# Four stacked graph layers on one core: isolated-node iterations placed in the weighting stage and the neighbour passes, source rows gathered while counting, a one-hot product for the last logits

### Which function is being tuned?

```python
x = layernorm(x + L0(x, ...))   # attention over edges; k, v from x[src], q from x[dst], e from (msg, cos(rel_t)) @ W_e; + x @ W_skip
x = layernorm(x + L1(x, ...))   # three convolutions, sum over neighbours of h[src] * deg_out[src]**-0.5, * deg_in[dst]**-0.5, @ W + b
x = layernorm(x + L2(x, ...))   # twice: h = leaky(mean of (h[src] + e) @ W1.T + (h @ W3.T if isolated else h @ W2.T))
x = layernorm(x + L3(x, ...))   # a = leaky_relu([h[src], h[dst], e @ w_edge.T] @ w_attn.T); softmax over the edges of dst
def _layernorm(x, axis=-1, eps=1e-05):
    return (x - mean(x)) / sqrt(var(x) + eps)
```

### Which lines change?

The diff is long; its core is below.

- Counting: GpSimd gathers x at the sources while the counting runs, and stores the rows; the row scatter loads them and scatters one row of 264 floats (message, x at the source, record), with 5 buffers where it had 3.
- Messages: only 4 gathers per group remain, and x at the source arrives with the message rows. The value is made by adding one product with W_v - W_k to the key's sum in PSUM, where it had three products.
- Weights are loaded during the row scatter and prepared inside the message stage.
- Weighting and the 49 edge iterations of the dense stage share one loop of 59 steps. The multiplication by attention and two further operations go to GpSimd, and three scalings to ScalarE.
- The 98 node iterations are spread over the five passes (25, 24, 18, 21 and 12%), between the steps of each pass. Most of the dense and pass PSUM tiles go from two banks to one.
- A source without a row reads one of 128 shared rows, where it read one of 8. The sum flags are loaded per group, not once.
- The last logits: a one-hot matrix per tile, a 128x196 product per tile, and a masked sum on VectorE, in place of the 196 gathers.

```diff
+                            pool.indirect_dma_start(
+                                out=xs0[:, h, k, :], out_offset=None, in_=a["x"][:, :],
+                                in_offset=bass.IndirectOffsetOnAxis(ap=node_i[:, 1, t:t + 1], axis=0),
+                                bounds_check=N - 1, oob_is_err=False).then_inc(xs0_in[h].sem, 16)
...
-            BUF = 3
+            BUF = 5
...
+                        sp.dma_start(row[:, h, :, D:2 * D], rows_of(xs0_d, g)).then_inc(rows_in[h].sem, 16)
                         sp.dma_start(row[0:FULL_P, h, :, 0:D], msg_v[:, g * K:(g + 1) * K, :]).then_inc(rows_in[h].sem, 16)
...
-                        for c, to in ((0, xs), (1, xd)):
-                            for k in range(K):
-                                t = n * K + k
-                                pool.indirect_dma_start(
-                                    out=to[:, s, k, :], out_offset=None, in_=a["x"][:, :],
+                        for k in range(K):
+                            t = n * K + k
+                            pool.indirect_dma_start(
+                                out=xd[:, s, k, :], out_offset=None, in_=a["x"][:, :],
...
-                            pe.matmul(v_ps[:, :], w_v[:, :], xs_t[:, n % 3, :], start=True, stop=False)
-                            pe.matmul(v_ps[:, :], w_e1[:, :], msg_t[:, n % 3, :], start=False, stop=False)
-                            pe.matmul(v_ps[:, :], w_e2[:, :], cos_t[:, n % 2, :], start=False, stop=True).then_inc(made_v.sem, 1)
...
+                            pe.matmul(kv_ps[n % 2][:, :], w_vk[:, :], xs_t[:, n % 4, :], start=False, stop=True, skip_group_check=True).then_inc(made_v.sem, 1)
...
+        nt_ps, nm_ps, gt_ps, nu_ps = (bank(dense, f"{name}_ps") for name in ("nt", "nm", "gt", "nu"))
...
-                nx_ps, ny_ps = bank(ps, "nx_ps"), bank(ps, "ny_ps")
-                nm_ps = [bank(ps, f"nm_ps{s}") for s in range(2)]
-                gt_ps = [bank(ps, f"gt_ps{s}") for s in range(2)]
-                nu_ps = [bank(ps, f"nu_ps{s}") for s in range(2)]
...
+                    for it in range(DENSE_G):
+                        weigh_dve(dve, it)
                         dense_dve(dve, it)
...
+            elif GROUPS <= g < NG:
...
+                for k in range(K):
+                    made = dve.scalar_tensor_tensor(y2[:, g % 6, k, :], nm_ps[:, chunk(k)], inv_n[:, now, 0, k:k + 1], b3_mid[:, k, :], ALU.mult, ALU.add)
+                made.then_inc(y2n_ready.sem, 1)
...
+        FILL = [DENSE_G + (DENSE_ALL - DENSE_G) * part // 100 for part in (0, 25, 49, 67, 88, 100)]
+        SC, SM = 6, 4
+        STEPS_C = GROUPS + 8
...
+                        for it in range(STEPS_C):
+                            conv_dve(dve, it)
+                            for d in fill(part, it):
+                                dense_dve(dve, d)
...
+                        pe.matmul(p_ps[t % 4][:, 0:TILES], one_hot[:, (t // K) % 3, chunk(t % K)], attn_in[:, 1, :], start=True, stop=True).then_inc(picks.sem, 1)
...
+                                dve.scalar_tensor_tensor(picked[:, t % 4, :], tile_no[:, :], src_tile[:, t:t + 1], p_ps[t % 4][:, 0:TILES],
+                                                         ALU.is_equal, ALU.mult, accum_out=under[:, t:t + 1]).then_inc(pick_read.sem, 1)
```

More of the change, by code:

```diff
@@ L30 @@
 REC = 8
[L31 removed]
+ROW = 2 * D + REC
 NONE = SLOTS
@@ L291, in graph_kernel @@
                 s.spent(n)
+            for h in range(BX):
+                retire([(xs0_in[h], K * len(range(h, GROUPS, BX))), (xs0_out[h], len(range(h, GROUPS, BX)))])
             total = sb("total", [P, HI], F32, st)
@@ L808, in _ @@
                 def _(sp):
[L809 to L812, removed]
+                    AHEAD = 4
+                    for it in range(-AHEAD, GROUPS + 5):
                         n = it + AHEAD
@@ L902, in _ @@
                     act.wait_ge(consts.sem, consts.at(1))
[L903 to L904 removed]
+                    for it in range(GROUPS + 4):
                         n = it
@@ new lines, in graph_kernel @@
+        spread_n = sb("spread_n", [P, 2, 3, K], F32, dense)
+        inv_n = sb("inv_n", [P, 2, 3, K], F32, dense)
+        inv_2 = sb("inv_2", [P, 4, K], F32, dense)
+        shift_n = sb("shift_n", [P, 2, K], F32, dense)
+        rest = sb("rest_n", [P, K], F32, dense)
+        setup = signal("dense_setup")
+        x_in = [signal(f"x_in{s}", 16) for s in range(XB)]
+        x4_out = [signal(f"x4_out{s}", 16) for s in range(3)]
+        s_out = [signal(f"s_out{s}", 16) for s in range(2)]
+        x2_out = [signal(f"x2_out{s}", 16) for s in range(2)]
@@ new lines, in edge, with nodes_of, y2_done, dense_sp @@
+        def edge(g):
+            return g < GROUPS
+        def nodes_of(table, g):
+            at = min((g - GROUPS) * G, N - G)
+            return table[at:at + G, :].rearrange("(p k) d -> p k d", k=K)
+        def y2_done(engine, g):
+            if edge(g):
+                engine.wait_ge(y2e_ready.sem, y2e_ready.at(g + 1))
+            else:
+                engine.wait_ge(y2n_ready.sem, y2n_ready.at(g - GROUPS + 1))
+        def dense_sp(sp, it):
+            g = it + 3
+            if 0 <= g < NG:
+                if g >= XB:
+                    sp.wait_ge(turned_x.sem, turned_x.at(g - XB + 1))
+                rows = rows_d[g * G:(g + 1) * G, D:2 * D].rearrange("(p k) d -> p k d", k=K) if edge(g) else nodes_of(a["x"], g)
+                sp.dma_start(x_n[:, g % XB, :, :], rows).then_inc(x_in[g % XB].sem, 16)
+            g = it - 3
+            if 0 <= g < GROUPS:
+                sp.wait_ge(x1s_ready.sem, x1s_ready.at(g + 1))
+                sp.dma_start(rows_of(x1s_d, g), x1e[:, g % 2, :, :]).then_inc(s_out[g % 2].sem, 16)
+            g = it - 6
+            if 0 <= g < GROUPS:
+                sp.wait_ge(x2s_ready.sem, x2s_ready.at(g + 1))
+                sp.dma_start(rows_of(x2s_d, g), x2e[:, g % 2, :, :]).then_inc(x2_out[g % 2].sem, 16)
+            g = it - 8
+            if 0 <= g < GROUPS:
+                sp.wait_ge(g1o_ready.sem, g1o_ready.at(g + 1))
+                sp.dma_start(rows_of(g1s_d, g), g1e[:, g % 2, :, :]).then_inc(g1_out[g % 2].sem, 16)
+            g = it - LAG
+            if GROUPS <= g < NG:
+                m = g - GROUPS
+                sp.wait_ge(normed.sem, normed.at(m + 1))
+                if g == NG - 1:
+                    for s in range(3):
+                        sp.wait_ge(x4_out[s].sem, x4_out[s].at(len(range(s, m, 3))))
+                sp.dma_start(nodes_of(out, g), x4_n[:, m % 3, :, :]).then_inc(x4_out[m % 3].sem, 16)
@@ L1550, in _ @@
                     act.wait_ge(setup.sem, setup.at(1))
-                    for it in range(NG + LAG):
+                    for it in range(DENSE_G):
+                        weigh_act(act, it)
                         dense_act(act, it)
@@ L1651, in _ @@
+                        for it in range(-5, STEPS_C):
+                            conv_sp(sp, it)
+                            for d in fill(part, it) if it >= 0 else ():
+                                dense_sp(sp, d)
                         for s in range(3):
@@ new lines, in _ @@
+                def _(act):
+                    for it in range(STEPS_C):
+                        third_act(act, it)
+                        for d in fill(2, it):
+                            dense_act(act, d)
+                @block.vector
+                def _(dve):
+                    for it in range(STEPS_C):
+                        third_dve(dve, it)
+                        for d in fill(2, it):
+                            dense_dve(dve, d)
+            counts = [(s, GROUPS) for s in (prepared, term_ready, turned_c, scanned_c, made_z, u_ready, squared_u, summed_u, spread_ready, rooted, row_ready)]
@@ L1792, in _ @@
                         n = it
                         if n < GROUPS:
+                            all_in(pe, n)
+                            if n >= 1:
+                                pe.wait_ge(own_ready.sem, own_ready.at(n))
+                            if final and n >= 6:
+                                pe.wait_ge(x3_ready.sem, x3_ready.at(n - 5))
+                            for k in range(K):
+                                mm = pe.transpose(o_ps[:, chunk(k)], own[:, n % SM, k, :], ident[:, :])
@@ L1811, in _ @@
-                def _(act):
-                    for it in range(GROUPS + 5):
+                        n = it - 5
+                        if final and 0 <= n < GROUPS:
+                            pe.wait_ge(row_ready.sem, row_ready.at(n + 1))
+                            pe.wait_ge(own_ready.sem, own_ready.at(min(it + 1, GROUPS)))
+                            if it >= GROUPS:
+                                pe.wait_ge(x3_ready.sem, x3_ready.at(n))
+                            for k in range(K):
+                                mm = pe.transpose(o_ps[:, chunk(k)], to[:, n % 3, k, :], ident[:, :])
+                            mm.then_inc(turned_x3.sem, 1)
@@ new lines, in conv_pe @@
```

(8 more changed lines are left out.)

1841 lines of the change are left out of this document (949 added, 892 removed).

### What does the profiler show before the change?

The page is one execution under the profiler, slowest core; times in us unless marked ns, Lnnn a source line. Parts: engine busy times, 40 slices in busy tenths (PEclk is TensorE's granted clock), DMA queues, the critical chain, the costliest instruction groups (busy, mean ns, idle before and its releaser), DMA issues. The chain is left out here.

```text
span 4941.1 us, 55977 instructions
## 1 busy us (share of the span) xinstructions
PE 3221.0 (65%) x14713; PEld 2196.7 (44%) x14713; DVE 2873.1 (58%) x8312; ACT 1778.0 (36%) x4377; POOL 2234.2 (45%) x2170
## 2 busy tenths in 40 slices
PE   5765555188883877878888868788776667720232
PEld 0133233045451655556556545566444657720231
DVE  7975555132323989999999933334564448820342
ACT  0022112044441235557777733334332437720010
POOL 0056666477770000000000067676775767647577
PEclk9977777589996998888898867767556879955555
DMA  0011111355553953332222244598896767710122
GB/s 4 2 39 43 42 41 43 67 167 177 168 163 105 283 185 124 127 119 73 82 82 82 68 127 156 150 167 181 170 178 175 215 197 235 234 32 1 34 82 65
DMA packets 445991, 578.87 MB, mean 117 GB/s; under 512 B 104097, under 2 KB 217395, under 8 KB 445549
## 3 DMA queue, kind: packets, MB, share of 16 engines
q1 hardware_dynamic: 376685, 487.09, 30.6%
q0 software_dynamic: 68992, 88.20, 11.3%
HBM read 370.50 MB, written 233.38 MB: 122 GB/s over the span
## 5 line engine op out<-in xcount | busy, mean ns | idle before, releaser
L1598 POOL DMA_INDIRECT xg_c<-x1d_d,src_row x196 | 217.9, 1112 | 1439.0 <-DMA xg_c<-x1s_d 1384.1
L1598 POOL DMA_INDIRECT xg_c<-r_d,src_row x392 | 415.6, 1060 | 175.8 <-issue 128.0
L446 POOL DMA_INDIRECT row<-table_d,node_i x196 | 198.5, 1013 | 316.7 <-DVEq L471 257.3
L1335 PE MATMUL nm_ps<-b_four,ones 1*128 1x512 f32 x294 | 176.2, 681 | 179.5 <-DVE x_n L1466 177.0
L460 POOL DMA_INDIRECT rows_d<-row,slot_i x196 | 196.6, 1003 | 202.3 <-issue 194.7
L542 PE MATMUL run_ps<-hot_hi,hot_lo 128*128 128x391 bf16 x196 | 85.0, 434 | 271.9 <-DVE hot_hi L483 271.5
L851 POOL DMA_INDIRECT xs<-in_x,ids x196 | 208.6, 1064 | 101.8 <-issue 59.4
L2237 POOL DMA_INDIRECT out<-x_f,out_row x196 | 202.9, 1035 | 100.9 <-issue 57.0
L2125 POOL DMA_INDIRECT under<-za_d,src_row x196 | 195.3, 996 | 111.2 <-issue 62.2
L1598 POOL DMA_INDIRECT xg_c<-x2d_d,src_row x196 | 200.3, 1022 | 99.5 <-issue 54.3
L1598 POOL DMA_INDIRECT xg_c<-g1d_d,src_row x196 | 199.3, 1017 | 89.7 <-issue 56.5
(11 more groups left out here) (406 smaller groups left out, 9433.3 us busy)
## 6 DMA issues: line engine op xcount, KB each, us to landing
x_n<-in_x SPq DMA_DIRECT2D x98, 256.0 KB, 2.9
out<-x_n SPq DMA_DIRECT2D x98, 256.0 KB
m_d<-m_c SPq DMA_DIRECT2D x98, 256.0 KB, 4.7
r_d<-r_c SPq DMA_DIRECT2D x98, 256.0 KB
m_in_c<-m_d SPq DMA_DIRECT2D x98, 256.0 KB
e_c<-rows_d SPq DMA_DIRECT2D x98, 256.0 KB
msg<-rows_d SPq DMA_DIRECT2D x49, 256.0 KB, 4.2
rel_b<-rel_d SPq DMA_DIRECT2D x49, 256.0 KB, 4.7
```

Of the source, the lines that this page charges most:

```text
L446: pool.indirect_dma_start(out=row[:, h, k, D + 5:ROW], out_offset=None, in_=table_d[:, :], in_offset=bass.IndirectOffsetOnAxis(ap=node_i[: ...
L1335: pe.matmul(nm_ps[g % 2][:, :], ones[0:1, :], b_four[0:1, :], start=True, stop=False)
L1598: pool.indirect_dma_start(out=xg[:, s, k, :], out_offset=None, in_=table, in_offset=bass.IndirectOffsetOnAxis(ap=src_row[:, t:t + 1], axis=0),
```

### How fast was the old version?

| what | before |
|---|---|
| time, median of 3 | 4942.18 us |
| the profiled execution's own time | 4942.85 us |
| its span in the trace | 4941.1 us |
| mean granted TensorE clock over the span | 0.772 |
| TensorE busy | 3221.0 us (65%) |
| VectorE busy | 2873.1 us (58%) |
| ScalarE busy | 1778.0 us (36%) |
| GpSimd busy | 2234.2 us (45%) |
| moved by DMA | 578.87 MB |

### What was expected?

No single engine was taken to bound the kernel; each stage has its own limit, with TensorE limiting the merged passes. Terms: 4942 - 270 - 135 + 50 - 30 - 50 - 75 = 4432, stated as 4430 us, range 4230 to 4650.

### Did it help?

Slower: a run takes 14.6% more time than it did.

| what | before | after |
|---|---|---|
| time, median of 8 runs on one chip | 4936.04 us (4922.47 to 4953.35) | 5655.84 us (5650.3 to 5664.38) |
| ratio after / before, 95% interval | | 1.1456 (1.1437 to 1.1474) |
| the profiled execution's own time | 4942.85 us | 5650.4 us |
| mean granted TensorE clock | 0.772 | 0.736 |
| TensorE busy | 3221.0 us (65%) | 3468.7 us (61%) |

The change makes the kernel 14.6% slower. No engine has much more work: TensorE gains 248 us of busy time, while the span gains 708 us (4941.1 to 5648.6). Most of what grows is waiting.

The account below looks back on a forecast made before the run.

Parts of the forecast that it names:

- TensorE becomes the limit of the passes, with 15% on top: 1930 us for 2200: Five passes with node iterations: TensorE's 1689 us plus 15% gives 1930 us where the two took 2200, minus 270.
- weighting with the edge iterations stays at 540 us: Weighting stage: VectorE relieved, ScalarE gains about 4 us per step, single banks chain the engines; about 540 us again, no change.
- The rival: Node and edge steps: single banks make a serial chain, 14 us for each of 147 iterations, near 5050 us; slower 0.06.
- my other terms (-240): Terms outside the passes: messages -135, counting +50, scatter -30, weight loads -50, last logits -75; weighting nothing.
- Messages: Message stage: half of 392 gathers leave, TensorE's 430.86 us sets the pace, about 430 us for 565, minus 135.
- Counting: Counting: gathers moved into it need 261 us from about 30 us on and outlast it, plus 50 us.
- Row scatter: Row scatter: the wider scatter with five buffers saves 30 us.
- Weight loads: Weight loads: they leave the path, saving 50 us.
- Last logits: Last logits: lose a wait of 258.0 us, gain 196 small products at an estimated 1 us each, minus 75.

### Why was the prediction wrong?

**The main cause.** The change made the kernel 14.6% slower, 4936.04 to 5655.84 us, because it turned pipelines into rings: closed chains of waits in which TensorE, ScalarE and VectorE (and in one stage SyncE) take turns instead of working side by side. Three of them were shown by single changes.

- The one whose repair alone gave back most: in the three convolution passes the block that prepares the next group's operand was moved behind the one that reads the last result. With that order alone put back the kernel took 5329.6 us for 5655.84, and the passes with the node iterations 2398 us for 2718. The page "PSUM — Partial Sum Buffer" of the Trainium skill, section "Engine vs sequencer instructions", says that the queues of ScalarE, VectorE and GpSimd are strictly first in, first out, and that products start and complete in program order. The convolution passes agree: in the second one a ready operand waited in VectorE's queue behind the read of the last result, and a step took 8.2 us, where it takes 5.7 with the order put back and the node iterations out of the way.
- In the weighting stage the store of a buffer of edge rows was issued last in SyncE's program order, with only two buffers behind it. Issued one step earlier it made the stage 852 us for 1012 and the kernel 5490.18 us.
- PSUM products of the dense iterations had two banks in turn and have one, so TensorE may write the next one only after ScalarE and VectorE have read the last. With the 98 node iterations in a stage of their own, single banks took 1147 us and two banks for three of the tiles 691 us, the instructions being the same: 456 us. The page "PSUM — Partial Sum Buffer" of the Trainium skill, section "Summary: rules for kernel authors", says that whoever reads PSUM while products run should have TensorE write a different bank, or at least a different quadrant, with semaphores by bank; in this pair the kernel that does so is the one with 691 us. Between the steps of the passes, where the change puts these iterations, other work fills part of such waits, and the price of the single banks was not measured there by itself. What was: with the order put back, passes and node iterations took 2398 us together with single banks, and 691 + 1564 = 2255 us apart with two in the node stage.

**The clock is part of it.** In the ring with single banks TensorE's granted clock was 0.68, with two banks 0.89. The bias product of 1x512 took 1.09 us where the clock was granted in full (2.4 GHz) and 2.07 us where it was granted by half (1.2 GHz). TensorE's busy time was 744.84 and 519.29 us for the same products, so 226 us more stand in TensorE's own operations, beside a difference of 456 us. Since TensorE is in the ring, a longer product lengthens the step; how the 456 us divide between clock and waits was not measured.

**Step "TensorE becomes the limit of the passes, with 15% on top: 1930 us for 2200".** This is the step that failed. I added up the busy times of two stages (1689 us of TensorE) as if their engines could run freely beside each other, and paid for single banks and program order with a flat 15% (which would be 1942, not 1930). Measured were 2718 us. No engine was the limit: TensorE was busy for 1802.61 us, at a granted clock of 0.71. The work that the change moves is also less than I took: the dense iterations that go to the passes took 612 us before, not 722, as my window began 14 steps too early. So the fair figure of before is 2090 us and of TensorE's work 1603, and the loss is 628 us. Of these 320 are the order of the blocks. 143 more are the placing with single banks, against the node iterations apart with two. The last 165 remain even so: 79 in the node iterations (691 for 612) and 86 in the passes (1564 for 1478), and their cause is open.

That the passes take in the node iterations at a gain holds as long as both have single banks: with the change's order they took 2718 us together and 1148 + 1800 = 2948 apart, with the order of before 2398 together and 1147 + 1579 = 2726 apart. It does not hold against two banks: 2255 us apart.

**Step "weighting with the edge iterations stays at 540 us".** Measured 1012, where the same steps had taken 650. I looked only at what each engine has to do: TensorE's 434.49 us, VectorE relieved, ScalarE plus 4 us per step. The work was indeed small (ScalarE 380.81 us). What the step needed was the order within it: 160 of the 362 us came from the late store. The remaining 202 us do not come from merging the two loops: apart, with two banks for the dense tiles, the new loops took 338 + 569 = 907 us, more than the 852 merged. They lie in the new loops themselves, 338 us for 190 in weighting and 569 for 460 in the first 59 dense steps. For weighting the timeline shows a ring of 7.5 us through TensorE and ScalarE; which of the many reorderings costs the dense steps was not found.

**The rival was the mechanism.** I named the serial chain through TensorE, ScalarE and VectorE as the strongest way to be slower, gave being slower 0.06 in all and put it at 5050 us. The mechanism came true, the number did not, and it does not follow from my own figures: 147 iterations at 14 us are 2058 us, 986 more than the 1072 of the dense stage, and with unchanged passes and my other terms (-240) that gives 5688. That this lies near 5655.84 is luck, as the single rings measured are others: 11.7 us per step for the node iterations alone, and one in the passes that I left out with "a pass time nearly unchanged". The rows to give it more weight were there: VectorE was busy for 679.50 us of a window of 722, which leaves no slack for taking turns, and the diff shows both the banks and the moved blocks.

**The small terms.** Messages: said -135, measured -195. The window went to 370 us with TensorE busy for 303.04; I had taken its busy time of before, 430.86, as the new pace, though two products of seven went. Counting: said +50; the first gather of table rows, which follows it, starts at 317.0 where it did at 261.1, +56. Row scatter: said -30, measured about +80; GpSimd's wait in front of the scatters for which the profile shows no releaser went from 194.7 to 277.4 us. The wider row is a candidate, and no run tried it. Weight loads: said -50, measured -30. Last logits: said -75, where my own terms give -62 (a wait of 258.0 us against 196 products at 1 us); measured -190, as the 196 tiles took 110 us in all. I had priced a product at 1 us because the granted clock was 0.52 there, when TensorE had only 25.32 us of work in 300; with work the clock was 0.89.

**What stays open.** Why the row scatter is slower; what makes the first 59 dense steps cost 569 us for 460, the node iterations 691 for 612 and the passes 1564 for 1478; and how fast the change would be with all three repairs and the nodes in the passes. That was not run: there four PSUM tiles of the dense iterations and up to four of the pass stand at once, and no stage of either kernel has more than eight. The kernel with weighting alone, two banks for three tiles of all dense iterations, the nodes outside the passes and the convolution order of before took 5061.87 us (ratio 1.0216, 1.0195 to 1.0238). So with these three out of the way the change is still slower. By its windows it loses 135 us up to the messages, 148 in weighting, 109 and 58 in the dense steps and 85 in the passes, and wins 195 in the messages, 30 in softmax and 190 in the last logits: 120 us more in the profiled spans (5061.2 for 4941.1).

### What carries over to other kernels?

Before busy times are added for two stages that are to share a loop, draw for each PSUM bank and each buffer the closed chain from its write over its last read to its next write, within the program order of every engine; a ring that closes within one step is a bound on the step, whatever the busy shares say. Taking one bank of a pair away can cost much of the overlap (here 1147 us for 691, or 11.7 us for 7.1 per step), and more than the merge gives (328 us with single banks and the order of before, 2726 to 2398). Cut the windows of before at the very step at which the change cuts. In a step, first comes what another engine needs to go on (the next group's operand, the store that frees a buffer), then the reading of old results.

### What did the runs show of the hardware that was not expected?

- In a ring TensorE's clock fell beside the waits. The same 2540 or so products took 744.84 us at a granted clock of 0.68 and 519.29 us at 0.89, and only the number of banks differed. In the weighting loop, which turned from 190 to 338 us, the granted clock went from 0.96 to 0.60.
- In one weighting step SyncE needed 4.9 us (2001.91 to 2006.82) to come from the first DMA issue to the last, and a store of 256 KB held its buffer for 5.2 us from the start of its issue (2006.82 to 2012.01).
- A one-hot product with a masked sum read from it took about 0.56 us per tile (110 us for 196, TensorE busy for 82.90 and VectorE for 101.84), where the 196 gathers had started one per 1.32 us (4370.7 to 4627.3) and their stage had taken 300 us.
